# State-space loop: every fourth product with C on GpSimd, with DMA-broadcast C rows and re-sized rings of buffers

### What is the reference?

```python
x_dbl = u @ x_proj_w
dt, Bm, Cm = jnp.split(x_dbl, [DT_RANK, DT_RANK + D_STATE], axis=-1)
delta = jax.nn.softplus(dt @ dt_w + dt_b)
A = -jnp.exp(A_log)
dA = jnp.exp(jnp.einsum('bld,dn->bldn', delta, A))
dBu = jnp.einsum('bld,bln,bld->bldn', delta, Bm, u)

def step(hst, inp):
    dA_t, dBu_t, C_t = inp
    hst = dA_t * hst + dBu_t
    y = jnp.einsum('bdn,bn->bd', hst, C_t)
    return (hst, y)
...
h0 = jnp.zeros((u.shape[0], D_INNER, D_STATE), u.dtype)
_, ys = lax.scan(step, h0, (dA.transpose(1, 0, 2, 3), dBu.transpose(1, 0, 2, 3), Cm.transpose(1, 0, 2)))
y = ys.transpose(1, 0, 2) + u * D
```

### What does the change do?

BRING goes from 4 to 3, HRING from 3 to 4, and dBu and h have SRING = 3 buffers instead of two; two spare buffers go. The C rows are written to DRAM beside the B rows. Of every four units the last one's product with C runs on GpSimd, from a row that the sync queue loads into one of two buffers Cs ahead of each load of B rows. GpSimd issues this product of unit m-2 after dBu of unit m. Constants of buffers (`lost`) and waits of TensorE follow.

```diff
-BRING = 4
-HRING = 3
+BRING = 3
+HRING = 4
+SRING = 3
+SHARE = 4
...
-        Brow = sb("brow", [DS, TOK])
+        Brow = sb("brow", [2 * DS, TOK])
         Bs = [sb(f"bs{i}", [P, BG, CH]) for i in range(BRING)]
-        dBu = [sb(f"dbu{i}", [P, DH, CH]) for i in range(2)]
-        hst = [sb(f"h{i}", [P, DH, CH]) for i in range(2)]
+        Cs = [sb(f"cs{i}", [P, CH]) for i in range(2)]
+        dBu = [sb(f"dbu{i}", [P, DH, CH]) for i in range(SRING)]
+        hst = [sb(f"h{i}", [P, DH, CH]) for i in range(SRING)]
         hC = [sb(f"hc{i}", [P, DH, CH]) for i in range(HRING)]
-        spare = [sb(f"spare{i}", [P, DH, CH]) for i in range(2)]
...
+        def on_pool(m):
+            return m % SHARE == SHARE - 1
+
+        def dve_unit(m):
+
+            return m - m // SHARE
+
+        def wait_read_out(eng, m):
+
+            if on_pool(m):
+                eng.wait_ge(pool_hC_ready, m // SHARE + 1)
+            else:
+                eng.wait_ge(hC_ready, dve_unit(m) + 1)
...
                 sp.wait_ge(rows_out[c], 16)
                 if p >= BRING:
                     sp.wait_ge(dBu_ready, BG * (p - BRING + 1))
+                if p > 1:
+                    sp.wait_ge(pool_hC_ready, p - 1)
+                last = DS + (g + 1) * BG - 1
+                sp.dma_start(Cs[p % 2][:], brows[last:last + 1, c * CH:(c + 1) * CH].to_broadcast([P, CH])
+                             ).then_inc(c_loaded[p % 2], 16)
                 sp.dma_start(Bs[p % BRING][:], brows[g * BG:(g + 1) * BG, c * CH:(c + 1) * CH].unsqueeze(0)
                              .to_broadcast([P, BG, CH])).then_inc(b_loaded[p % BRING], 16)
...
+            def read_out(m):
+                pool.wait_ge(h_ready, m + 1)
+                pool.wait_ge(c_loaded[m // SHARE % 2], 16 * (m // SHARE // 2 + 1))
+                if m >= HRING:
+                    pool.wait_ge(hC_used, m - HRING + 1)
+                row = Cs[m // SHARE % 2][:].unsqueeze(1).to_broadcast([P, DH, CH])
+                pool.tensor_tensor(hC[m % HRING][:], hst[m % SRING][:], row, ALU.mult).then_inc(pool_hC_ready, 1)
+
+            for m, c, n in units():
...
                 if m % BG == 0:
                     pool.wait_ge(b_loaded[m // BG % BRING], 16 * (m // BG // BRING + 1))
-                if m > 1:
-                    pool.wait_ge(h_ready, m - 1)
+                if m >= SRING:
+                    pool.wait_ge(h_ready, m - SRING + 1)
                 row = Bs[m // BG % BRING][:, m % BG, :].unsqueeze(1).to_broadcast([P, DH, CH])
-                pool.tensor_tensor(dBu[s][:], du[:, :, c * CH:(c + 1) * CH], row, ALU.mult).then_inc(dBu_ready, 1)
+                pool.tensor_tensor(dBu[m % SRING][:], du[:, :, c * CH:(c + 1) * CH], row, ALU.mult
+                                   ).then_inc(dBu_ready, 1)
+                if m > 1 and on_pool(m - 2):
+                    read_out(m - 2)
+            read_out(UN - 1)
...
-                act.activation(Brow[:, c * CH:(c + 1) * CH], bank[c % 2][0:DS, :], ACT.Copy).then_inc(rows_ready, 1)
+                act.activation(Brow[:, c * CH:(c + 1) * CH], bank[c % 2][0:2 * DS, :], ACT.Copy).then_inc(rows_ready, 1)
...
-                if m > 1:
-                    dve.wait_ge(hC_ready, m - 1)
+                if m >= SRING:
+                    wait_read_out(dve, m - SRING)
...
-            advance(0, 0)
-            for m, c, n, s in units():
+            advance(0)
+            for m, c, n in units():
                 if m + 1 < UN:
-                    advance(m + 1, (m + 1) % 2)
-                read_out(m, s)
+                    advance(m + 1)
+                if not on_pool(m):
+                    read_out(m)
...
-            broadcast(0, 0, 0, 0)
-            for m, c, n, s in units():
-                if m + 1 < UN:
-                    broadcast(m + 1, (m + 1) // DS, (m + 1) % DS, (m + 1) % 2)
+            broadcast(0, 0, 0)
+            for m, c, n in units():
+                if m + 1 < UN and not on_pool(m + 1):
+                    broadcast(m + 1, (m + 1) // DS, (m + 1) % DS)
                 add(m, c, n)
```

More of the change, by code:

```diff
@@ L1332, in mamba @@
         b_loaded = [sem(f"b_loaded{i}") for i in range(BRING)]
+        c_loaded, pool_hC_ready = [sem(f"c_loaded{i}") for i in range(2)], sem("pool_hC_ready")
         dA_ready, dBu_ready, h_ready, hC_ready, hC_used = (
@@ L1344, in units @@
             for m in range(UN):
-                yield m, m // DS, m % DS, m % 2
+                yield m, m // DS, m % DS
+        def on_pool(m):
[7 more added lines that the diff above has]
+                eng.wait_ge(hC_ready, dve_unit(m) + 1)
         def over_chunks(u, dbc, dl):
@@ L1476, in _ @@
             act.wait_ge(negA_ready, 1)
-            for m, c, n, s in units():
+            for m, c, n in units():
+                s = m % 2
                 if n == 0:
@@ L1544, in _ @@
             over_chunks(convolve, b_and_c, lambda c: None)
-            lost = [x[:] for x in (*hst, *spare[:2])]
+            lost = [x[:] for x in (*hst, hC[2])]
             for c in range(NCH):
@@ L1562, in _, with advance, read_out @@
             dve.wait_ge(dA_zero, 2)
-            def advance(m, s):
+            def advance(m):
                 dve.wait_ge(dA_ready, m + 1)
                 dve.wait_ge(dBu_ready, m + 1)
-                if m > 1:
-                    dve.wait_ge(hC_ready, m - 1)
-                v.tensor_tensor_scan(hst[s][:].rearrange("p h t -> p (h t)"),
-                                     dA[s][:].rearrange("p h b t -> p (h b t)"),
-                                     dBu[s][:].rearrange("p h t -> p (h t)"), 0.0, ALU.mult, ALU.add
+                if m >= SRING:
+                    wait_read_out(dve, m - SRING)
+                v.tensor_tensor_scan(hst[m % SRING][:].rearrange("p h t -> p (h t)"),
+                                     dA[m % 2][:].rearrange("p h b t -> p (h b t)"),
+                                     dBu[m % SRING][:].rearrange("p h t -> p (h t)"), 0.0, ALU.mult, ALU.add
                                      ).then_inc(h_ready, 1)
-            def read_out(m, s):
+            def read_out(m):
+                j = dve_unit(m)
                 dve.wait_ge(h_ready, m + 1)
-                dve.wait_ge(c_psum, m + 1)
+                dve.wait_ge(c_psum, j + 1)
                 if m >= HRING:
                     dve.wait_ge(hC_used, m - HRING + 1)
-                v.tensor_tensor(hC[m % HRING][:], hst[s][:], pC[s][:].unsqueeze(1).to_broadcast([P, DH, CH]), ALU.mult
-                                ).then_inc(hC_ready, 1)
+                v.tensor_tensor(hC[m % HRING][:], hst[m % SRING][:], pC[j % 2][:].unsqueeze(1).to_broadcast([P, DH, CH]),
+                                ALU.mult).then_inc(hC_ready, 1)
             def gated(c):
@@ L1686, in _, with broadcast @@
             pe.wait_ge(z_ready, DH * NCH)
[L1688 to L1691, removed]
+            def broadcast(m, c, n):
+                j = dve_unit(m)
+                if j > 1:
+                    pe.wait_ge(hC_ready, j - 1)
+                pe.matmul(pC[j % 2][:], pick[:, DS + n:DS + n + 1].to_broadcast([BCR, P]), BC[:, c * CH:(c + 1) * CH],
                           start=True, stop=True).then_inc(c_psum, 1)
@@ L1699, in add @@
                         pe.matmul(acc[h][:], diagD[:, h], U[:, h, c * CH:(c + 1) * CH], start=True, stop=False)
-                pe.wait_ge(hC_ready, m + 1)
+                wait_read_out(pe, m)
                 for h in range(DH):
@@ L1711, in _ @@
             pe.wait_ge(h_ready, UN)
-            pe.wait_ge(hC_ready, UN)
+            pe.wait_ge(hC_ready, UN - UN // SHARE)
             def project(c):
@@ L2227, in sandwich @@
     ys = nc.dram_tensor("sorted_results", (NROW + 1, E), F32, kind="Internal").ap()
-    brows = nc.dram_tensor("state_inputs", (DS, TOK), F32, kind="Internal").ap()
+    brows = nc.dram_tensor("state_inputs", (2 * DS, TOK), F32, kind="Internal").ap()
     with ExitStack() as ctx:
```

### Where does the old version spend its time?

The page is one execution under the profiler, slowest core; times in us unless marked ns, Lnnn a source line. Parts: engine busy times, 40 slices in busy tenths (PEclk is TensorE's granted clock), DMA queues, the critical chain, the costliest instruction groups (busy, mean ns, idle before and its releaser), DMA issues. The chain is left out here.

```text
span 1248.5 us, 13245 instructions
## 1 busy us (share of the span) xinstructions
PE 782.5 (63%) x3866; PEld 484.4 (39%) x3867; DVE 709.5 (57%) x1416; ACT 356.2 (29%) x616; POOL 488.5 (39%) x446
## 2 busy tenths in 40 slices
PE   3445566655680068797882649456666667478995
PEld 2113333332430068797882623122222223325652
DVE  5334444445689712232221876899999996632225
ACT  2313333334230012232220015643333331113331
POOL 5422222001231066677674130467676661350015
PEclk9758777778696579999897868789999999599998
DMA  1223333321500035767551617133233200611112
GB/s 51 91 73 122 113 112 110 112 87 65 205 1 17 3 100 215 223 228 244 198 200 45 242 31 119 21 67 68 67 78 79 46 1 1 251 42 28 34 33 63
DMA packets 63189, 121.23 MB, mean 97 GB/s; under 512 B 13582, under 2 KB 39480, under 8 KB 60706
## 3 DMA queue, kind: packets, MB, share of 16 engines
q1 hardware_dynamic: 55714, 107.28, 27.4%
q0 software_dynamic: 7424, 13.32, 4.5%
HBM read 95.45 MB, written 26.86 MB: 98 GB/s over the span
## 5 line engine op out<-in xcount | busy, mean ns | idle before, releaser
L1702 PE MATMUL m_acc<-m_hc,identity 128*128 128x512 f32 x256 | 128.1, 624 | 85.8 <-DVE m_hc L1579 85.8
L1424 POOL TENSOR_TENSOR m_dbu<-m_du,m_bs 128x1024 f32<-128x1024 f32 x64 | 152.4, 2382 | 74.2 <-DVE m_h L1569 74.0
L438 DVE TENSOR_REDUCE a_mx<-a_s 128x2 f32<-128x512 f32 x128 | 85.2, 686 | 135.9 <-PE a_s L540 134.6
L1569 DVE TENSOR_TENSOR_SCAN m_h<-m_da,m_dbu 128x1024 f32<-128x1024 f32 x64 | 146.5, 2290 | 9.3 <-ACT m_da L1483 1.5
L1081 DVE TENSOR_TENSOR e_a<-e_px,e_silu 128x480 f32<-128x480 f32 x64 | 42.1, 658 | 149.8 <-ACT e_silu L1046 146.5
L1483 ACT ACTIVATE m_da<-m_delta,m_nega 128x510 f32<-128x510 f32 x128 | 83.0, 680 | 147.6 <-DVE m_h L1569 139.3
L406 ACT ACTIVATE a_pt<-a_s 128x512 f32<-128x512 f32 x128 | 74.4, 598 | 175.9 <-PE a_s L549 174.9
L549 PE MATMUL a_s<-a_qs,a_ks 99*128 99x256 bf16 x256 | 58.4, 318 | 85.1 <-DMA a_qs<-a_mp 70.4
L1702 PEld LDWEIGHTS m_acc<-m_hc,identity 128*128 128x128 f32 x256 | 44.8, 192 | 160.8 <-DVE m_hc L1579 127.3
L1017 POOL DMA_INDIRECT pick_results<-e_out,e_idx_out x80 | 79.5, 994 | 41.7 <-issue 30.6
L1005 POOL DMA_INDIRECT e_g<-expert_rows,e_idx_in x80 | 77.1, 964 | 32.9 <-issue 19.5
(11 more groups left out here) (347 smaller groups left out, 1497.8 us busy)
## 6 DMA issues: line engine op xcount, KB each, us to landing
w<-in_w1T_dram SPq DMA_DIRECT2D x16, 1536.0 KB
m_bs<-state_inputs SPq DMA_DIRECT2D x16, 1024.0 KB, 8.6
w<-in_w2T_dram SPq DMA_DIRECT2D x16, 768.0 KB
pick_results<-a_zero SPq DMA_DIRECT2D x16, 512.0 KB, 4.4
c_z<-pick_results SPq DMA_DIRECT2D x16, 512.0 KB, 9.9
a_bounce<-a_part SPq DMA_DIRECT2D x8, 768.0 KB
s_ug<-in_ug_dram SPq DMA_DIRECT2D x1, 3584.0 KB
a_qs<-a_bounce SPq DMA_DIRECT2D x16, 192.0 KB
```

The source lines that it names most:

```text
L438: dve.tensor_reduce(mx[:, hh, h, :], ps1[h % 2][:], AX.X, ALU.max, negate=True).then_inc(rows_maxed, 1)
L1424: pool.tensor_tensor(dBu[s][:], du[:, :, c * CH:(c + 1) * CH], row, ALU.mult).then_inc(dBu_ready, 1)
L1569: v.tensor_tensor_scan(hst[s][:].rearrange("p h t -> p (h t)"), dA[s][:].rearrange("p h b t -> p (h b t)"), dBu[s][:].rearrange("p h t -> ...
L1702: x = pe.matmul(acc[h][:], ident[:], hC[m % HRING][:, h, :], start=False, stop=(n == DS - 1))
```

### What were the times without the change?

| | |
|---|---|
| median of 3 runs | 1250.24 us (1241.25 to 1251.51) |
| the profiled execution's own time | 1250.16 us |
| its span in the profile | 1248.5 us |
| busy in the span: TensorE (PE) | 782.5 us |
| busy: VectorE (DVE) | 709.5 us |
| busy: GpSimd (POOL) | 488.5 us |
| busy: ScalarE (ACT) | 356.2 us |
| state-space loop, first scan to the end of the last product with C | 812.27 to 1040.98 us |

### Faster or slower?

Run time went up by 2.5%.

| | before | after |
|---|---|---|
| median | 1248.45 us (4 runs, 1241.25 to 1251.51) | 1279.05 us (4 runs, 1272.18 to 1283.37) |
| ratio after to before | | 1.0248, 95% interval 1.018 to 1.0317 |
| span of the profiled execution | 1248.5 us | 1270.5 us |
| first scan to the end of the last product with C | 812.27 to 1040.98: 228.7 us | 802.36 to 1063.90: 261.5 us |
| from there to the end | 207.5 us | 206.6 us |

The kernel became 2.5% slower (the interval is 1.8% to 3.2%), 30.6 us by the medians. The loop grew by 32.8 us and what follows it is unchanged. The two spans differ by only 22.0 us because in this one profile after the loop was reached 9.9 us earlier.

A forecast was written before the change was run, and what follows sets the result against it. The prediction took a cycle of one load plus three GpSimd operations, 17.6 us per four units, as the bound: 48 us over 14 cycles, less 2 to 3, plus 1, less 4, about +42 us, giving 1292 us (1277 to 1304).

The forecast's parts named there:

- VectorE sets the pace before, 3.54 us for a unit: Loop before the change: VectorE is the limit, scan 2.29 us and product 1.19 us repeating every 3.54 us.
- The chain is one load plus three GpSimd operations: Changed loop: the B load also waits for GpSimd's product two groups back, so four units need at least this.
- A load costs 10.4 us with its issues: Sync queue in the loop: B rows and C row land in about 10.0 us, plus 0.4 us for the issues.
- Three GpSimd operations cost 7.2 us: GpSimd in the loop: three operations at 2.41 us each, from two taking 4.81 us, added to the load.
- A cycle of 17.6 us against 14.15 us, 14 times, costs 48 us: Loop after unit 7: each four-unit cycle is 3.45 us longer, over 14 cycles, adding 48 us.
- The last product on GpSimd costs about 1 us: End of the loop: the last product with C runs on GpSimd, off VectorE's pace, adding about 1 us.
- The first two groups give back 2 to 3 us, and units up to 7 don't see the chain: Start of the loop: units up to 7 don't see the longer cycle; the first two groups save 2 to 3 us.
- Slack at the ends takes 4 us off: Ends of the loop: slack against the old pace takes some 4 us off the added time.
- Without the chain VectorE would need 12.9 us for four units and the kernel 1231 us: Rival for the loop: the load isn't in the cycle, VectorE's 12.9 us rule, 1231 us; faster by over 1%: chance 0.06.

### Why the kernel got slower, and where the forecast was off

The cause, shown by experiment: the new wait of the sync queue closes a chain. The load of B group p stands behind the C row of the group, and that waits until GpSimd has made its product of group p-2, the last use of its buffer. GpSimd makes that product only after the first two dBu of group p-1, and two dBu later it needs group p. So four units can't take less than one load (issue, landing, restart) and three GpSimd operations. In one cycle of the loop these were 9.73 + 6.91 = 16.64 us; in the mean of 13 cycles they were 10.08 + 6.91 = 16.99 us, where four units before took 14.36 us (14.15 us where no chunk ends). With only the order of the two loads turned, so that the B rows are issued before the wait, the kernel took 1220.83 us instead of 1279.05 us; with a third C buffer and the order kept, 1221.53 us; with half of the B rows loaded (a kernel that computes something else), 1239.5 us in one run, and the mean cycle fell by the same 3.0 us as the load. Without that chain the change is a gain of 30 us (1220.83 against 1250.85 us).

The forecast was 1292 us, between 1277 and 1304; measured were 1279.05 us, inside the range, 2 us above its low end. The mechanism was right; the added time was put at 42 us and came out at 31 us. Point by point:

- "VectorE sets the pace before, 3.54 us for a unit": right; before it showed no idle time beyond the first scan's 1.5 us in the loop.
- "The chain is one load plus three GpSimd operations": right, and the decisive step. What decided was which operation's completion releases an issue and which operation needs the landing. By busy time alone both engines fit (12.40 us of VectorE and 11.57 us of GpSimd in the cycle of 16.64 us).
- "A load costs 10.4 us with its issues": a little too high. From the start of a group's second pair of dBu to the start of the next group are 10.08 us in the mean of 13 cycles, between 9.42 and 10.74 us. The forecast took 10.0 us for the landing and 0.4 us for issues; the median landing of the B rows was 9.4 us, and the issues and the restart took the rest. Behind the 256 KB of the C row the B rows landed 1.0 us later than the 8.4 us of before; with the new rings and no C row it was 8.5 us.
- "Three GpSimd operations cost 7.2 us": too high, 6.91 us. Started without a wait in front they follow each other every 2.3 us; two dBu before had been read as 4.81 us, from a pair (921.34 us) whose second operation had to wait for the scan that ended at 923.71 us. Two dBu that wait for nothing take 4.64 to 4.67 us.
- "A cycle of 17.6 us against 14.15 us, 14 times, costs 48 us": too high. Between the scan of unit 8 and that of unit 60 lie 13 cycles, of 16.99 us against 14.36 us in the mean, and they cost 34.2 us (828.13 to 1048.95 us, against 839.18 to 1025.84 us). Of the 14 us too much, 11 us are the length of the cycle and 3 us the fourteenth cycle, which isn't paid: no load follows the last group, and from the scan of unit 60 to the end of the loop are 15.0 us against 15.1 us before.
- "The last product on GpSimd costs about 1 us": right, it ended at 1063.90 us, 1.3 us after VectorE's last product.
- "The first two groups give back 2 to 3 us, and units up to 7 don't see the chain": they gave 1.1 us (25.8 us from the first scan to that of unit 8, against 26.9 us), because unit 8 already waited: the load of its group could be issued only after the product of unit 3, and VectorE stood idle for 1.45 us ahead of the scan of unit 8.
- "Slack at the ends takes 4 us off": this term was taken from no row. It is about as large as the one cycle counted too many, 3.45 us at the forecast's own price, but the forecast gave no such reason, so that the two cancel is luck.
- "Without the chain VectorE would need 12.9 us for four units and the kernel 1231 us": this missed the third state buffer. The step from product to scan fell from 1.33 to 1.12 us, so four units take 12.12 us, and the kernel without the chain ran in 1221 us. The rings alone, with all products left on VectorE, gave 1236.91 us, so of the 229 - 199 = 30 us that the loop can gain, 13.0 us come from the rings and 16.8 us from the product moved to GpSimd (loops of 228.7, 215.7 and 198.9 us, one trace each; the medians divide it as 13.9 and 16.1 us).

On contention between the two engines: a scan with one input in SBUF and one in PSUM kept its 2.28 us beside GpSimd operations running without a pause. Ahead of the loop before, a VectorE addition with both inputs in SBUF took 3.36 us beside dBu, against 1.23 us while GpSimd was idle, and the two dBu running at that time took 6.60 us together instead of 4.66 us:

```profile
792.76 1.23 DVE L1555 TENSOR_TENSOR m_h<-m_h,m_hc 128x1024 f32<-128x1024 f32 x1
...
802.97 6.60 POOL L1424 TENSOR_TENSOR m_dbu<-m_du,m_bs 128x1024 f32<-128x1024 f32 x2
...
804.01 3.36 DVE L1555 TENSOR_TENSOR m_spare<-m_spare,m_gt 128x1024 f32<-128x1024 f32 x1
```

The Trainium skill, "SBUF — State Buffer", section "SBUF: two separate sides", says that VectorE and GpSimd exclude each other when, among other cases, the VectorE operation has two SBUF inputs and GpSimd's reads SBUF; both observations agree with it. No VectorE operation of the loop has two SBUF inputs, which fits with the share moved to GpSimd having cost VectorE nothing.

### What carries over to other kernels?

When work moves to an engine that also feeds a load queue, write down for each load whose completion issues it and which operation needs it, and count how many units lie between; the load and the operations in between, divided by those units, are a floor for the pace however idle the engines are. Take the mean over the loop, not one cycle: here cycles of the same four units ran from 16.35 to 17.66 us. A wait in an in-order queue holds everything behind it: put the transfer that needs no such wait in front of it, or give the waiting one a buffer more. Price the parts of a change apart: here the rings alone gained 13 us of the loop and the moved product 17 us, while one wait between two loads took back 63 us.

### What did the runs show beyond the expected?

In these traces a wait for the operation just ahead on VectorE isn't free. The product with C takes 1.19 us in both cases, but the next scan starts 1.33 us after the product's start where it waits for that very product (902.43 to 903.76 us before), and 1.12 us after it where it waits for an earlier one, as with the new rings and all products on VectorE. That the wait does this, and not the larger rings, is seen at a chunk's end in the trace before, where the operation behind the product does not wait for it and starts 1.11 us after it:

```profile
930.70 1.19 DVE L1579 TENSOR_TENSOR m_hc<-m_h,m_pc 128x1024 f32<-128x1024 f32 x1
931.81 1.28 DVE L1586 TENSOR_TENSOR m_sz<-m_sz,m_acc 128x512 f32<-128x512 f32 x2
```

Over 64 units this 0.2 us is 13 us. The Trainium skill, "VectorE: DVE Perf Modes", section "The DRAIN you can't avoid", says of a chain of copies that "the semaphore costs nothing extra here"; these traces differ for a scan that waits for the product just ahead of it, and the measurement decides.

TensorE's granted clock fell: in the changed kernel's loop it was 0.83 of 2.4 GHz, a mean of stretches at its two levels, and in the loop before 0.98. In each cycle TensorE waited 2.5 to 6.3 us for GpSimd's product. After 5.02 us of waiting (at 901.44 us) the four products by the identity that followed took 3.42 us, after 2.71 us (at 885.10 us) 1.98 us. In the cycle from 894.43 to 911.07 us they were not on the chain, since VectorE waited for dBu in that time.
